# Tile order, bank rings and a divided reciprocal in a two-layer attention and feed-forward kernel

## The edit

Before the scores of batch 0, the four a0 units that need only the first queries and keys now follow one another, ahead of the statistics of batch 1. Five of ten warm matmuls there are gone; xt0 and q0 of batch 1 move into the first set of scores, and the second q0 of batch 0 is read by ScalarE. GpSimd makes the inverse root for batch 1 after its own fills. The transposes t0 of the next batch come after one o0 of the present one. The division after d0 is cut in two halves of 128 columns; the second half, the new step d0_rest, stands after the first a0 of the next set and is what gives d0's bank free. The units a1 of the first batch, with what stands beside them, use eight banks in place of six.

```diff
--- before.py
+++ after.py
@@ -148,25 +148,19 @@
 
     step("moments", (0, 0))
     step("norm", (0, 0))
-    warm(3)
+    warm(2)
     small("xt0", (0,), "a", everything)
     small("k0", (0, 0), "a", everything)
     small("q0", (0, 0), "v", everything)
     small("k0", (0, 1), "a", everything)
+    for u in range(4):
+        two("a0", (0, u), "v", everything)
+    small("q0", (0, 1), "a", everything)
+    small("k0", (1, 0), "a", everything)
+    warm(2)
     step("moments", (0, 1))
-    two("a0", (0, 0), "v", everything)
-    two("a0", (0, 1), "v", everything)
-    warm(2)
-    small("q0", (0, 1), "v", everything)
+    small("t0", (0, 0), "v", everything)
     step("norm", (0, 1))
-    small("k0", (1, 0), "a", everything)
-    two("a0", (0, 2), "v", everything)
-    warm(2)
-    small("xt0", (1,), "a", everything)
-    two("a0", (0, 3), "v", everything)
-    small("q0", (1, 0), "a", everything)
-    warm(2)
-    small("t0", (0, 0), "v", everything)
     warm(1)
 
     def scores(b, g):
@@ -176,18 +170,19 @@
             units.append(("s0", (b, u), (at, at + 1), "a"))
 
     dense = {
-        (0, 0): [("v0", (0,), "a"), ("k0", (1, 1), "a"), ("moments", (0, 2), "")],
+        (0, 0): [("xt0", (1,), "a"), ("v0", (0,), "a"), ("q0", (1, 0), "a"), ("k0", (1, 1), "a"),
+                 ("moments", (0, 2), "")],
         (0, 1): [("q0", (1, 1), "a"), ("t0", (0, 1), "v"), ("kd", (), "a"), ("norm", (0, 2), ""), ("moments", (0, 3), "")],
         (0, 2): [("bv0", (), "v"), ("xt0", (2,), "a"), ("v0", (1,), "a"), ("qd", (2,), "a"), ("norm", (0, 3), "")],
-        (0, 3): [("xt0", (3,), "a"), ("t0", (1, 2), "v"), ("qd", (3,), "a")],
+        (0, 3): [("xt0", (3,), "a"), ("qd", (3,), "a")],
         (1, 0): [("v1", (4, 0), "a")],
         (1, 1): [("v1", (4, 1), "a"), ("w0", (0,), "v"), ("moments", (1, 0), "")],
         (1, 2): [("v1", (5, 0), "a"), ("norm", (1, 0), "")],
-        (1, 3): [("xt1", (0,), "a"), ("t0", (2, 2), "v")],
+        (1, 3): [("xt1", (0,), "a")],
         (2, 0): [("g1", (0,), "a"), ("v1", (5, 1), "a")],
         (2, 1): [("v1", (6, 0), "a"), ("w0", (1,), "v"), ("moments", (1, 1), "")],
         (2, 2): [("v1", (6, 1), "a"), ("norm", (1, 1), ""), ("v1", (7, 0), "a")],
-        (2, 3): [("v1", (7, 1), "a"), ("xt1", (1,), "a"), ("t0", (3, 2), "v")],
+        (2, 3): [("v1", (7, 1), "a"), ("xt1", (1,), "a")],
         (3, 0): [("g1", (1,), "a"), ("k1", (0, 0), "a"), ("v1", (0, 0), "a")],
         (3, 1): [("k1", (0, 1), "a"), ("v1", (0, 1), "a"), ("w0", (2,), "v"), ("moments", (1, 2), "")],
         (3, 2): [("k1", (0, 2), "a"), ("v1", (1, 0), "a"), ("norm", (1, 2), "")],
@@ -200,6 +195,8 @@
         due, tops_due = tops_due[:ahead], tops_due[ahead:]
         for key in due[:-1]:
             two("a0", key, "v", narrow0)
+        if g == 1 and b:
+            step("d0_rest", (b - 1,))
         scores(b, g)
         for key in due[-1:]:
             two("a0", key, "v", narrow0)
@@ -207,6 +204,8 @@
         if g:
             small("o0", (b, g - 1), "a", narrow0)
         if g == SETS - 1:
+            if b + 1 < B:
+                small("t0", (b + 1, 2), "v", narrow0)
             small("o0", (b, g), "a", narrow0)
         if g == 0 and b:
             small("d0", (b - 1,), "v", narrow0)
@@ -216,6 +215,7 @@
     step("table", (0,), "a")
     small("v1", (2, 0), "a", wide)
     small("d0", (B - 1,), "v", wide)
+    step("d0_rest", (B - 1,))
     for c in range(4, 6):
         small("k1", (0, c), "a", wide)
     small("v1", (2, 1), "a", wide)
@@ -270,10 +270,10 @@
     pairs = H // 2
     for c in range(pairs):
         for qt in range(TB):
-            double("a1", (0, c, qt), "v", wide)
-        place(beside[c], wide)
+            double("a1", (0, c, qt), "v", everything)
+        place(beside[c], everything)
         if c + 2 < pairs:
-            small("q1", (0, c + 2), "a", wide)
+            small("q1", (0, c + 2), "a", everything)
     step("parts1", (0,))
     for c in range(3):
         small("q1", (1, c), "a", wide)
@@ -722,7 +722,7 @@
                     if b >= 2:
                         pe.wait_ge(sem(f"{kind}_spread_{b}"), SETS * 16)
                         continue
-                    who = "v" if kind == "q0" and b == 0 else "a"
+                    who = "v" if (kind, b, u // 4) == ("q0", 0, 0) else "a"
                     pe.wait_ge(sem(f"{kind}_read_{who}"), when_read[kind, (b, u // 4), who])
                 for qt in range(TB):
                     for j in range(2):
@@ -1259,8 +1259,6 @@
             pool.wait_ge(sem("xn_ready"), 1)
             nc.gpsimd.memset(v0[:, :, :, :].rearrange("p t h e -> p (t h e)"), 1.0).then_inc(sem("v0_ones"), 1)
             pool.wait_ge(sem("v0_ones"), 1)
-            inverse_root(0, 1)
-            pool.wait_ge(sem("rstd_ready"), 2)
             nc.gpsimd.memset(q0_sb[:, 2:4, :, :].rearrange("p b g s -> p (b g s)"), 0.0).then_inc(
                 sem("rest_filled"), 1)
             pool.wait_ge(sem("bias0_loaded"), 2 * SETS * 16)
@@ -1277,6 +1275,7 @@
             then(nc.gpsimd.tensor_tensor(pick_sum[:, 0, :], pick_sum[:, 0, :], pick_sum[:, 1, :], ALU.add))
             nc.gpsimd.tensor_copy(pick_max, pick_sum[:, 0, :].unsqueeze(2).to_broadcast([P, pairs, P])).then_inc(
                 sem("pick_max_ready"), 1)
+            inverse_root(0, 1)
             nc.gpsimd.memset(table_row[:, :], 0.0).then_inc(sem("table_cleared"), 1)
             nc.gpsimd.memset(sums_c[:, :, :].rearrange("p h x -> p (h x)"), 1.0).then_inc(sem("sums_c_cleared"), 1)
             nc.gpsimd.memset(nm_part1[:, :, :, :].rearrange("p t j n -> p (t j n)"), 0.0).then_inc(
@@ -1457,6 +1456,11 @@
                 dve.wait_ge(sem("relu_ready"), b + 1)
                 nc.vector.tensor_tensor(xs[2][:, both, :], xs[2][:, both, :], xs[1][:, both, :], ALU.add).then_inc(
                     sem("pass_ready"), 1)
+
+            def divide(b, o, of):
+
+                then(nc.vector.reciprocal(rden0[:, of], bank(o, slice(S + of.start, S + of.stop))))
+                return nc.vector.tensor_tensor(heads0[b % 2][:, of], bank(o, of), rden0[:, of], ALU.mult)
 
             for kind, key, banks, readers in units:
                 if "v" not in readers:
@@ -1517,8 +1521,9 @@
                         dve.wait_ge(sem("d0_read_v"), b)
                         if b >= 2:
                             dve.wait_ge(sem("w0_filled"), b - 1)
-                    then(nc.vector.reciprocal(rden0, bank(o, slice(S, 2 * S))))
-                    signal(nc.vector.tensor_tensor(heads0[b % 2], bank(o, slice(0, S)), rden0, ALU.mult), kind)
+                    divide(b, o, slice(0, P))
+                elif kind == "d0_rest":
+                    divide(key[0], index["d0", key][1][0], slice(P, S)).then_inc(sem("d0_read_v"), 1)
                 elif kind in ("w0", "w1"):
                     b, layer = key[0], 0 if kind == "w0" else 2
                     dve.wait_ge(sem("bias_added"), layer * B + b + 1)
```

## The computation

```python
def _layernorm(x, axis=-1, eps=1e-05):
    m = jnp.mean(x, axis=axis, keepdims=True)
    v = jnp.var(x, axis=axis, keepdims=True)
    return (x - m) / jnp.sqrt(v + eps)
...
            scores = jnp.einsum('bhqd,bhkd->bhqk', q, k) / jnp.sqrt(jnp.float32(D_K))
            stable = scores - jnp.max(scores, axis=-1, keepdims=True)
            e = jnp.exp(stable)
            attn = e / jnp.sum(e, axis=-1, keepdims=True)
            ctx = jnp.einsum('bhqk,bhkd->bhqd', attn, v)
            ctx = ctx.transpose(0, 2, 1, 3).reshape(B, S, H * D_K)
            return ctx @ Wo.T + bo
...
    x = x + _L0_xattn_ref(_layernorm(x, axis=-1), ctx_1024, ctx_1024, ...)
    x = x + _L0_ffn_ref(_layernorm(x, axis=-1), ...)
    x = x + _L1_xattn_ref(_layernorm(x, axis=-1), ctx_1024, ctx_1024, ...)
    x = x + _L1_ffn_ref(_layernorm(x, axis=-1), ...)
```

## The kernel as it stood

| what | value |
|---|---|
| median of three runs | 357.8 us |
| the profiled execution: its own time, its span | 358.58 us, 356.5 us |
| PE busy | 330.9 us (93%) |
| DVE busy | 213.3 us (60%) |
| ACT busy | 172.0 us (48%) |
| POOL busy | 131.9 us (37%) |
| chain that ended last, by engine | PE 77%, DVE 18%, issue 3%, POOL 1% |
| PE waiting for the maxima of L1574 | 5.2 us in 9 waits |
| PE busy in the stretches 40 to 60, 60 to 80 us | 17.55, 17.67 us |
| granted clock in these stretches | 0.91, 1.00 |

### Its profile

How to read it: one execution, slowest core, us unless ns; L and a number is a source line. 1 busy time by engine, 2 the same in 40 slices (tenths; PEclk the granted TensorE clock), 3 DMA queues, 4 the chain that set the end, 5 groups by cost and what they waited for, 6 DMA issues and landing times.

```text
span 356.5 us, 7361 instructions
## 1 busy us (share of the span) xinstructions
PE 330.9 (93%) x2792; PEld 214.7 (60%) x2792; DVE 213.3 (60%) x401; ACT 172.0 (48%) x296; POOL 131.9 (37%) x162
## 2 busy tenths in 40 slices
PE   8989888899999999897999999999998989998966
PEld 4555444455566897454566666766654767665644
DVE  1979578784233342779544474564597566548864
ACT  3246456667864014425555556445754327364113
POOL 7711302020202002224555567545462665686020
PEclk9999899999999999999999999999999999999999
DMA  5896200002010000001000102001010021002000
GB/s 163 346 425 231 65 17 1 2 2 61 17 43 3 0 2 1 3 14 45 2 2 4 59 4 61 3 1 62 24 40 2 4 59 32 1 3 82 10 7 22
DMA packets 14114, 17.13 MB, mean 48 GB/s; under 512 B 3841, under 2 KB 12417, under 8 KB 13441
## 3 DMA queue, kind: packets, MB, share of 16 engines
q1 hardware_dynamic: 14080, 16.67, 13.7%
HBM read 15.50 MB, written 1.11 MB: 47 GB/s over the span
## 4 chain that ended last, share of the span: by engine, by line
PE 77%; DVE 18%; issue 3%; POOL 1%; ACT 0%; DVEq 0%; POOLq 0%
PE psum L656 74%; DVE nm L1499 4%; DVE neg_max L1574 4%; DVE rden L1520 1%; PE psum L680 1%; DVE rden L1601 1%; DVE stats L1389 1%; DVE xn L1401 1%; DVE cw_sum L1435 1%; POOL rstd L1253 1%; DVE late_sb L1624 1%; PE psum L963 1%; DVE r_q L1432 1%; PE psum L737 1%; DVE late_sb L1627 0%
## 5 line engine op out<-in xcount | busy, mean ns | idle before, releaser
L1574 DVE TENSOR_REDUCE neg_max<-psum 128x2 f32<-128x768 f32 x64 | 60.1, 956 | 43.0 <-PE psum L656 42.9
L1159 ACT ACTIVATE r_p<-psum 128x1536 f32<-128x1536 f32 x32 | 46.4, 1451 | 44.4 <-PE psum L656 44.3
L656 PE MATMUL psum<-r_q,r_ko 64*128 64x256 f32 x384 | 53.6, 376 | 0.0
L656 PE MATMUL psum<-r_p,r_v 128*32 128x256 f32 (+1 forms) x512 | 52.0, 397 | 0.0
L1252 POOL TENSOR_SCALAR veps<-mv 128x2 f32<-128x2 f32 x16 | 3.7, 229 | 130.1 <-DVE mv L1392 130.1
L1499 DVE TENSOR_REDUCE nm<-psum 128x2 f32<-128x512 f32 x64 | 39.6, 685 | 8.2 <-PE psum L656 8.1
L656 PEld LDWEIGHTS psum<-r_q,r_ko 64*128 64x128 f32 x384 | 42.4, 187 | 2.5
L1354 POOL TENSOR_TENSOR late_sb<-r_p 128x512 f32<-128x512 f32 x21 | 27.3, 1299 | 42.6 <-ACT r_p L1159 34.4
L1093 ACT ACTIVATE r_p<-psum 128x1024 f32<-128x1024 f32 x32 | 31.0, 1021 | 17.1 <-PE psum L656 17.1
L656 PEld LDWEIGHTS psum<-r_p,r_v 128*32 128x32 f32 (+1 forms) x512 | 23.0, 125 | 23.4 <-issue 12.0
L656 PE MATMUL psum<-nmt,r_w 64*128 64x512 bf16 (+1 forms) x128 | 32.8, 323 | 0.0
(11 more groups left out here) (164 smaller groups left out, 552.9 us busy)
## 6 DMA issues: line engine op xcount, KB each, us to landing
r_q<-in_tw SPq DMA_DIRECT2D x4, 1024.0 KB, 15.8
r_q<-inverse_rows SPq DMA_DIRECT2D x24, 128.0 KB, 3.0
late_sb<-in_late SPq DMA_DIRECT2D x1, 1484.0 KB, 10.5
r_ko<-in_mem_k SPq DMA_DIRECT2D x4, 256.0 KB, 4.0
rows_sb<-in_rows SPq DMA_DIRECT2D x1, 836.0 KB, 7.0
r_w<-in_wv SPq DMA_DIRECT2D x1, 512.0 KB, 11.3
r_w<-in_wk SPq DMA_DIRECT2D x1, 512.0 KB, 15.2
r_w<-in_wq SPq DMA_DIRECT2D x1, 512.0 KB, 19.7
```

What stands on the lines that cost most here:

```text
L656: return nc.tensor.matmul(o, w, m, start=start, stop=stop, skip_group_check=True)
L1159: nc.scalar.activation(p1[:, n % 2], scores1, ACT.Exp, scale=float(DK1) ** -0.5).then_inc(sem("s1_read_a"), 1)
L1574: signal(nc.vector.tensor_reduce(neg_max1[:, b % 2, qt, :, c], psum[:, o:o + 2, 0:keys], AX.X, ALU.max, negate=True), kind)
```

## On the chip

The edit cost 2.3% of the run time.

The changed kernel took 370.11 us in the median of four executions (364.27 to 375.31), the kernel before 358.03 us. The ratio is 1.0227, with a 95% interval of 1.017 to 1.0284: slower by about 8 us. The executions spread, and the ratio leaves out the two slowest (370.5 and 373.5 us of span), in which the granted clock was lower still, 0.959 and 0.954 in the mean against 0.976 in the profiled one.

What follows compares the result with a forecast made beforehand. TensorE and VectorE hand banks to each other, both idling in turn. Gains of 2.5 + 1.0 + 2.0 less 3.0 make 2.5 us, so 355.3; 0.5 for clock gives 355.8 us, range 352.5 to 359.8.

Steps and rivals of the forecast that it cites:

- Clock: Whole kernel: 0.5 us added to the forecast time for a possible lower granted clock.
- unlikely ways to slower: Strongest: PE idles 2.4 us at each divided reciprocal, clock falls twice there and once in the head: 361 us; slower 0.19.
- Division: After d0, in two batches: halves free its bank about 1.4 us later; loss 2.8 us, plus 0.2 for more instructions.
- Head: Before batch 0's scores: batch 1's next maxima start 4.2 us earlier, 1.7 given back at the first scores; gain 2.5 us.
- Transposes: Transposes behind an o0: the wait of 1.11 us goes, the one of 1.45 stays; gain 1.0 us.
- Eight banks: At three y1, where VectorE idles about 1.1 us each: most goes with more scores ahead; gain 2.0 us.

## Looking back

### Why the prediction was wrong

It said 355.8 us, 352.5 to 359.8, with 0.5 for faster. By the ratio, the changed kernel takes 366 us. The main cause is TensorE's clock: the profiled execution spent 17 us at 1.2 GHz, the one of before 3.4 us. In part this comes from longer standstills: the change makes TensorE wait 2.52 us (twice) where it had waited 1.07 us, and behind the second of them the granted clock fell to 0.50; another wait grew from 0.60 to 1.73 us and its stretch had a spell of 6.8 us. With unread matmuls placed in just these three waits, nothing else touched and every wait as long as in the changed kernel, the ratio went from 1.0227 to 1.0081: 5.2 of the 8.1 us lost, where the intervals allow 2.8 to 7.6.

The second cause is that the gains came short: 5.5 us were forecast for head, transposes and banks, and with the longer waits undone (division whole, bank pairs swapped back) those three gained 1 to 2 us at equal clock and nothing in time. As an estimate, the 10 us between forecast and result are 4.7 of clock (5.2 against 0.5), about 4 of gains that didn't come, and 1.1 for the wait that nobody forecast. The 2.9 us of loss that are left without the clock's part are then two waits longer by 1.45 us and one by 1.1, less what the gains were.

Point by point:

- **Clock: the step that failed.** The prediction added 0.5 us for a possible lower clock, and put the falls (twice behind the divided reciprocal, once in the head, 361 us) among the unlikely ways to slower. The forecast waits of 2.4 us came as 2.52. The fall behind the first wait didn't come in this execution, the one behind the second did, the head had its own from 18 to 22 us behind a wait of 1.39 us, and two more came that weren't named, at 169 and at 346 us. The one at 169 us set in 0.2 us after TensorE went idle, so it didn't follow the wait of 1.73 us that it lies in; pauses of 1.06 and 0.43 us stood ahead of it. Cost of a fall, by the same stretch with and without it: batch 0's projection to batch 1's took 20.51 and 19.11 us (1.4 us), the last y1 to the first exponentials of the second attention 14.33 and 12.64 us (1.7 us).
- **Division, 3.0 us of loss: right in mechanism and about in size.** The bank came free 1.45 us later, twice. With the division whole again alone the kernel took 361.68 us, ratio 1.0108: 4.3 us less (1.7 to 6.9), and 3.1 us less at equal mean clock (spans of 359.3 and 362.4 us at 0.976).
- **Head, 2.5 us of gain: right in mechanism; it came against this execution of before, but a transfer caps it.** The addition came at 14.48 us, where 15.5 was forecast (the forecast end of the maxima near 14.8 takes a start near 9.8, which the prediction didn't say; they started at 9.01). The second set's maxima began 1.7 us earlier than before (23.88 against 25.57) with a spell of low clock in between, and 2.6 us earlier (22.96) in the kernel with the fitted matmuls, which had no such spell. But that kernel then waited 1.30 us for a transfer: the heads of batch 2's keys and queries go out to memory and come back spread over the partitions. Its scores of batch 2 began at 42.97 and those of the changed kernel at 42.90, so the transfer sets this point in both. In the kernel before they began at 45.50 and didn't wait for it, but behind its own spell of low clock (timeline of TensorE):
```profile
42.62 2.95 PE L656 MATMUL psum<-r_p,r_v 128*32 128x256 f32 x32
45.50 1.61 PE L656 MATMUL psum<-r_ko 32*128 32x256 bf16 x24
```
At full clock such 32 matmuls took 1.93 us at 61.64. So part of the lead of 2.6 us is the other kernel's spell, and an execution of before without it leaves less to gain. The prediction didn't look at this transfer.
- **Transposes, 1.0 us of gain: mis-sized.** The wait of 1.11 us is gone, and at the second batch's boundary the next maxima came 9.38 us after the projection was added and not 10.19, so 0.8 us. At the third boundary, where no maxima were left to wait for, TensorE waited 0.41 us for the addition behind the transposes, and that batch gave back about 0.5: 18.30 us with the division whole against 17.84.
- **Eight banks, 2.0 us of gain: mis-sized.** From batch 3's projection to the last y1 the kernel took 51.33 us against 52.05: 0.7 us. The prediction counted three y1 with a pause of VectorE of 1.1 us each; only two y1 stand in this stretch. The pause at one shrank from 1.16 to 0.77 us, the one at the other stayed at 1.09, and one ahead of maxima shrank from 0.90 to 0.57.
- **Bank pairs: a step left out.** The head has two calls of `warm` fewer, each of which counts in the ring, and so two bank pairs were swapped 150 us on, which made a wait of 1.73 us out of 0.60. With the pairs alone swapped back the kernel took 363.45 us, ratio 1.0154: 2.6 us less, which the intervals don't tell from nought. The prediction didn't follow the ring to the end of the stage.

With both the division whole and the bank pairs swapped back the ratio is 0.9995 (0.9947 to 1.0042): what was left of the change, a forecast gain of 5.5 us, is worth nothing that can be measured in time. It is 1 to 2 us ahead at equal mean clock, and has a low clock more often.

The Trainium skill, page "TensorE: Matmul & The Clock Gate", section "A second HAM failure mode: psum-queue depth-cycling", tells of a kernel whose TensorE idles briefly between groups of matmuls as it cycles through PSUM banks, so that its clock swings between two levels; the trace here agrees in part, with 0.50 behind a wait for a bank of 2.52 us at 70 us, and not behind one of the same length at 50 us. The same page (section "Terms") puts the penalty at half the time spent at half clock. As an estimate by it, a spell of 3.4 us would cost 1.7 us; the stretches here lost 1.4 us for one spell and 1.7 us for the doubled one at 169 to 175 us, less than the page's rule where TensorE also waits.

Open: which pauses are followed by a fall. In three profiled executions (the changed kernel, the one with the old head, the one with only the bank pairs swapped back) TensorE waited 2.52 us behind each of the two divisions; the clock fell behind the second each time and behind the first never. The wait of 1.73 us stands in the run with the division whole too, and there the clock fell 1.5 us into it, not 0.2. The spell at 346 us stands in a pause of TensorE of 2.8 us that the kernel before has as well, there without a fall; that the change causes it wasn't shown.

Open too: which part of the change lowers the clock. The thinned head, with five of ten warm units gone, is a rival that no run excludes. With the old head and both waits of 2.52 us one of eight executions had a mean clock of 0.981 or less; with the new head and without the longer waits it was six of ten, in the changed kernel all four, with the fitted matmuls none of seven. A spell between 18 and 24 us was in four of six profiled executions with the new head, where TensorE waits 1.07 to 1.39 us, and in neither of the two with the old one, where it waits 0.45 us. The old head came back only together with the old bank pairs (361.2 us, ratio 1.0124), and no run took it back alone.

### What to carry to other kernels

Price a longer wait of the matmul engine at the wait plus a chance of a spell at half clock behind it, and before moving the reader of a bank, ask what stands in front of the release: half an operation, another unit, half an operation frees the bank later than the whole operation did. In a schedule that deals banks by a running counter, list the banks of every later unit before and after an edit, since a unit more or fewer, even one whose result nobody reads, changes who waits for whom a hundred microseconds on. When the clock varies from execution to execution, compare executions at equal mean clock as well: that tells the waits from the clock. And a short fill of unread matmuls that is sure to fit in the wait is a cheap test of the clock: it leaves every wait as long as it is. Look where the clock falls, too: a spell that sets in as the wait begins isn't due to its length.

### What the runs showed of the hardware that was not expected

With the division whole, the profiled execution had 14 us at half clock with TensorE busy throughout (busy time by stretch):
```profile
115.00:129.00 14.00, 14.00 (x56) 11.72 (x55) 2.77 (x4) 0.00 (x0) 0.00 (x0) 0.53 0.00 0
```
The executions with too many unread matmuls (122 to 136 us) and with both the division whole and the bank pairs swapped back (113 to 127 us) had the same, and it sets in 2.7 us into the same 64 matmuls in each. The changed kernel's profiled execution had 1.00 there. With the division whole, and in the changed kernel (timelines of TensorE):
```profile
113.05 11.41 PE L653 MATMUL psum<-gdiag,r_q 128*128 128x64 f32 x64
...
130.33 7.25 PE L653 MATMUL psum<-gdiag,r_q 128*128 128x64 f32 x64
```
```profile
116.16 7.34 PE L656 MATMUL psum<-gdiag,r_q 128*128 128x64 f32 x64
...
126.83 7.25 PE L656 MATMUL psum<-gdiag,r_q 128*128 128x64 f32 x64
```
From the first of these groups to the second it is 17.28 us against 10.67, so this spell costs 6.6 us, more than any other. These are fp32 matmuls of the feed-forward stage with nothing to wait for, so this fall isn't one behind a wait; its cause wasn't tried. The kernel before has executions some 6 us longer as well (spans of 361.8 and 362.4 us at a mean clock of 0.976, two of eleven); whether they had this spell isn't known, as they weren't profiled.

A reciprocal of 128 columns took 0.96 us, one of 256 columns 1.76: two halves cost 0.15 us more than the whole.
